# A graph layer with tensor-product messages: coefficients in pairs of PSUM banks, wide products, node rows on ScalarE's queue

## Chip, cores, metric

One core of one Trainium2 chip. The metric is the device time of one execution in microseconds. There are three runs of the kernel before, and one profiled execution.

## The reference

```python
def reference(x, src, dst, edge_attr_9, w0, w1, w2, w3, w4):
    # x (100000, 128): 32 scalars and 32 three-vectors per node; 50000 edges, sorted by dst
    s = _tensor_product(x[src], edge_attr_9, [w0, w1, w2, w3, w4])   # (50000, 128)
    out = jax.ops.segment_sum(s, dst, num_segments=100000) / sqrt(10)
    y = x + out
    return (y - mean(y)) / sqrt(var(y) + 1e-5)                      # over the 128 features
```

`_tensor_product` sums five paths. Each multiplies the scalar or vector part of the gathered row with the degree 0, 1 or 2 part of the nine edge attributes through fixed 3j coefficients, and then mixes 32 channels with a 32x32 weight. As the kernel has it: five products of the transposed row (128 features by 512 edges) with coefficient tiles that are linear in the edge attributes, c = 0 to 4, and seven matmuls with 32-column weights.

## The kernel before

The edges are cut into NQ = 98 blocks of QE = 512, the nodes into NO = 98 tiles of 1024 (OT = 8 groups of 128 rows). The program is written out by hand, slot by slot, with no loop at run time: slot q handles edge block q and, LAG = 7 slots behind, node tile o = q - 7. Every engine has its own slot function (`pe_slot`, `dve_slot`, `act_slot`, `pool_slot`, `sp_slot`), its instructions run in the order written, and semaphores tie the engines together.

Edges. GpSimd gathers the rows x[src] of block q + 3 with four indirect transfers into one of WINS = 4 buffers `xg` (L499). TensorE transposes block q + 1 into the bank `xt_ps` (L524), ScalarE copies it to `xts` (L732). Harmonics (attributes split in three bf16 parts) come from a scratch in memory, two blocks at a time, into `ht` (L294, SP's queue). TensorE forms coefficient tile c of 512 columns in one of three banks, `c_ps[c % 3]` (L537), and VectorE multiplies: `prod[c] = xts * c_ps` (L677), in the order c = 2, 0, 1, 3, 4. Seven matmul groups ("mt", L590 and L593) mix channels into `mt_ps`, ScalarE copies to `mts` (L762), TensorE transposes back into a bank `m_ps` (L580), ScalarE copies to `mrow` (L750 a small cast of the node numbers, L751 the rows) and stores to the scratch `msg_scratch` (L773).

Nodes. As the edges are sorted, the messages of 128 nodes lie in a window of 128 rows, whose start was counted in the prologue. SP reads eight starts into registers (L793) and issues eight window loads (L803) for tile o + 3, then the load of the node rows of tile o + 2 into `xn` (L814), which waits for the add of two tiles earlier. GpSimd computes the local node numbers `dloc` (L513), VectorE a mask of zeros and ones (L722), TensorE 32 small matmuls mask x window into `agg_ps` ("aggregation", L552). VectorE adds the node rows, `ha_y = xn + agg_ps` (L686, tile o - 1), takes statistics (L606 and the small L614, L615, L620, L626), and after ScalarE's square root (`std`, L642) the reciprocal `rstd` (L631) and `nmr`, minus mean times reciprocal (L636). ScalarE applies both, 8 x 128 columns (L646, in parts of 3 and 5), and stores the tile from its queue (L767).

TensorE's order in a slot is: message transposes, mt, aggregation, c3 and c4, x-transposes of the next block, c2, c0, c1 of the next block. VectorE's is: add, product 2, `rstd`, product 0, `nmr`, product 1, statistics, product 3, small ones, product 4, one small one, mask, one small one. ScalarE's is: `std`, message copy, three applies, `mts`, store of the tile before, store of messages, five applies, `xts`.

A prologue of some 35 us loads tables and counts window starts. The adds run from 74.8 to 761.0 us. PE_TILES = 0, so everything that depends on `PE_TILES` being above zero isn't in the program.

## Time and profile before

| | |
|---|---|
| median of 3 runs | 775.57 us (773.11 to 776.35) |
| the profiled execution's own time | 775.89 us |
| its span | 774.1 us |
| VectorE, TensorE, ScalarE, GpSimd busy | 694.2, 549.5, 517.4, 430.9 us |
| moved by DMA | 216.78 MB, mean 280 GB/s |
| DMA queues, share of 16 engines' time | SP's (q1) 52.1%, ScalarE's (q10) 26.0%, GpSimd's (q0) 13.7% |

The span reaches from the first to the last instruction of the program. Busy times are unions over an engine's instructions. DMA share is the mean of what the core's 16 DMA engines were busy. "remote" in a wait means that the profile shows no releaser on this core, "issue" that the engine waited for nothing that the profile shows.

### The profile page before, as it was taken

To read this page: it belongs to the slowest core of one execution; us is meant where nothing else is said; L and a number is where in the kernel's file an instruction comes from. 1 tells how busy PE (TensorE), PEld (TensorE's weight loads), DVE (VectorE), ACT (ScalarE), POOL (GpSimd) and SP (SyncE) were. 2 spreads that over 40 slices of the span, in tenths; PEclk is the share of its full clock that TensorE was granted. 3 is DMA by queue.
4 is the path that set the end of the run, shared out by engine and by line. 5 is a ranking of instruction groups with operands and counts; after the bars stand their busy time and mean duration, and the time that the engine had idled before them with its cause. 6 is when DMAs were issued, how large, how long until landed. Compare 5 with 4: busy or idle time off the path is not lost.

```text
span 774.1 us, 20254 instructions
## 1 busy us (share of the span) xinstructions
PE 549.5 (71%) x5725; PEld 276.0 (36%) x5820; DVE 694.2 (90%) x2121; ACT 517.4 (67%) x1313; POOL 430.9 (56%) x502
## 2 busy tenths in 40 slices
PE   2788587777787767877777776877777787777431
PEld 1234243333443433433333343444333343433220
DVE  4599789989999999999899898999988999999863
ACT  1464477767777776777677675777767767766755
POOL 7675465656666656666646655666556656652000
PEclk9999899999999999999999998999999999999755
DMA  6258899999999999999999999999999999999884
GB/s 184 66 146 228 239 287 289 306 300 315 291 316 309 318 299 297 298 305 287 304 297 321 292 300 287 292 317 309 286 297 299 313 298 303 321 298 292 271 248 173
DMA packets 175151, 216.78 MB, mean 280 GB/s; under 512 B 25039, under 2 KB 129396, under 8 KB 175031
## 3 DMA queue, kind: packets, MB, share of 16 engines
q1 hardware_dynamic: 133814, 112.04, 52.1%
q10 hardware_dynamic: 28673, 77.64, 26.0%
q0 software_dynamic: 12544, 25.72, 13.7%
q8 instruction: 49, 0.80, 0.4%
q14 instruction: 71, 0.58, 0.3%
HBM read 134.82 MB, written 80.41 MB: 278 GB/s over the span
## 4 chain that ended last, share of the span: by engine, by line
DVE 26%; SPq 26%; DMA 22%; issue 13%; PE 6%; ACT 3%; another core or an unknown queue 2%; ACTq 0%; POOL 0%; DVEq 0%; POOLq 0%
SPq L803 21%; DVE prod L677 10%; DMA xn<-nodes_in 9%; DMA msg_scratch<-mrow 7%; DVE st L606 6%; DVE ha_y L686 5%; DMA ht<-harm_scratch 5%; SPq L793 3%; SPq L814 2%; PE c_ps L537 2%; ACT on L646 2%; PE agg_ps L382 2%; PE mt_ps L590 1%; PE mt_ps L593 1%
## 5 line engine op out<-in xcount | busy, mean ns | idle before, releaser
L499 POOL DMA_INDIRECT xg<-x,src_tab x392 | 407.5, 1039 | 146.0 <-issue 138.7
L646 ACT ACTIVATE on<-ha_y,nmr,rstd 128x128 f32<-128x128 f32 x784 | 322.1, 484 | 148.9 <-DVE nmr L636 116.8
L677 DVE TENSOR_TENSOR prod<-xts,c_ps 128x512 f32<-128x512 f32 x490 | 324.1, 667 | 23.8 <-remote 21.1
L537 PE MATMUL c_ps<-ht,gsel_sb 128*128 128x512 bf16 x395 | 143.6, 401 | 163.5 <-DMA ht<-harm_scratch 87.7
L606 DVE BATCH_NORM_STATS2 st<-ha_y 128x6 f32<-128x128 f32 x784 | 160.2, 274 | 0.0
L686 DVE TENSOR_TENSOR ha_y<-xn,agg_ps 128x1024 f32<-128x1024 f32 x98 | 118.7, 1211 | 18.1 <-DMA xn<-nodes_in 18.0
L552 PE MATMUL agg_ps<-win,mask 64*64 64x128 f32 x3136 | 112.8, 282 | 28.3 <-DVE ha_y L686 28.3
L552 PEld LDWEIGHTS agg_ps<-win,mask 64*64 64x64 f32 x3136 | 88.5, 137 | 113.0 <-issue 113.0
L537 PEld LDWEIGHTS c_ps<-ht,gsel_sb 128*128 128x128 bf16 x490 | 42.7, 98 | 234.1 <-DVE prod L677 112.5
L590 PE MATMUL mt_ps<-prod,w_sb 128*32 128x512 f32 x784 | 117.4, 674 | 1.0 <-DVE prod L677 1.0
L513 POOL TENSOR_TENSOR dloc<-win,node_base 128x8 f32<-128x8 f32 x98 | 20.0, 204 | 176.0 <-DMA win<-msg_scratch 161.4
L593 PE MATMUL mt_ps<-prod,w_sb 128*32 128x512 f32 x588 | 107.8, 626 | 0.0
L722 DVE TENSOR_TENSOR mask<-iota_f,dloc 128x512 f32<-128x512 f32 x98 | 66.8, 682 | 6.2 <-issue 4.2
L762 ACT COPY mts<-mt_ps 128x512 f32<-128x512 f32 x98 | 55.7, 569 | 16.7 <-PE mt_ps L593 16.6
L580 PE MATMUL m_ps<-cst_sb,mts 128*128 128x128 f32 x392 | 64.7, 292 | 2.1 <-issue 1.3
L732 ACT COPY xts<-xt_ps 128x512 f32<-128x512 f32 x98 | 55.8, 569 | 8.7 <-PE xt_ps L524 7.3
L524 PE MATMUL xt_ps<-cst_sb,xg 128*128 128x128 f32 x392 | 58.8, 273 | 0.0
L580 PEld LDWEIGHTS m_ps<-cst_sb,mts 128*128 128x128 f32 x392 | 53.1, 151 | 11.8 <-issue 5.9
L751 ACT COPY mrow<-m_ps 128x512 f32<-128x512 f32 x98 | 56.7, 579 | 0.0
L524 PEld LDWEIGHTS xt_ps<-cst_sb,xg 128*128 128x128 f32 x392 | 48.9, 141 | 9.4 <-issue 0.4
L593 PEld LDWEIGHTS mt_ps<-prod,w_sb 128*32 128x32 f32 x588 | 26.0, 119 | 70.7 <-issue 70.7
L750 ACT CAST mrow<-dst_tab 128x4 f32<-128x4 int32 x98 | 18.4, 187 | 33.8 <-PE m_ps L580 31.6
(67 smaller groups left out, 220.3 us busy)
## 6 DMA issues: line engine op xcount, KB each, us to landing
win<-msg_scratch SPq DMA_DIRECT2D x784, 64.5 KB
xn<-nodes_in SPq DMA_DIRECT2D x98, 512.0 KB
out<-on ACTq DMA_DIRECT2D x98, 512.0 KB
msg_scratch<-mrow ACTq DMA_DIRECT2D x98, 258.0 KB
xg<-x,src_tab POOLq DMA_INDIRECT x392
ht<-harm_scratch SPq DMA_DIRECT2D x48, 60.0 KB
...
```

Of the source, the lines that this page charges most:

```text
L499: pool.indirect_dma_start(out=xg[:, b, t, :], out_offset=None, in_=x[:, :], in_offset=bass.IndirectOffsetOnAxis(ap=src_tab[:, c:c + 1], ax ...
L524: last = nc.tensor.transpose(xt_ps[:, t * P:(t + 1) * P], xg[:, b, t, :], ident)
L537: nc.tensor.matmul(c_ps[c % 3][:, :], gsel_sb[:, c * P:(c + 1) * P], ht[:, s % WINS * QE:(s % WINS + 1) * QE], start=True, stop=True).then ...
L552: last = nc.tensor.matmul(agg_ps[c * CN:(c + 1) * CN, j, :], mask[b * WN:b * WN + NR // RT, ho, i, :], win[b * WN:b * WN + NR // RT, w, i, ...
L580: last = nc.tensor.transpose(m_ps[:, t * P:(t + 1) * P], mts[:, t * P:(t + 1) * P], perm)
L590: nc.tensor.matmul(mt_ps[c * MUL:(c + 1) * MUL, :], wc, prod[:, 1 - h, c, :], start=True, stop=(c == 0), tile_position=(0, c * MUL))
L593: last = nc.tensor.matmul(mt_ps[c * MUL:(c + 1) * MUL, :], w_sb[:, (1 + c) * MUL:(2 + c) * MUL], prod[:, 1 - h, 4, :], start=False, stop=T ...
L606: last = nc.vector.bn_stats(st[:, sl, j, :], yt[:, j, :])
L646: last = nc.scalar.activation(ot[:, j, :], yt[:, j, :], ACT.Identity, bias=nmr[:, sl, j:j + 1], scale=rstd[:, sl, j:j + 1])
L677: v.tensor_tensor(prod[:, h, c, :], xts[:, h, :], c_ps[c % 3][:, :], ALU.mult).then_inc(s_prod, 1)
L686: v.tensor_tensor(y[:, y1, PE_TILES:OT, :], xn[:, y1 * OT + PE_TILES:(y1 + 1) * OT, :], agg_ps[:, PE_TILES:OT, :], ALU.add).then_inc(s_yv, 1)
L803: sp.dma_start(win[:, w, i, :], rows).then_inc(s_win[w], 16)
```

## The change

- **Coefficients.** The three banks `c_ps` become two pairs of two banks. Slot by slot the pairs change roles: c2 and then c3, c4 use one, c0 and c1 the other. One semaphore step per group: 3 a slot instead of 5. VectorE multiplies c0 with c1, and c3 with c4, in one instruction of 2 x 512 columns, with `xts` repeated. Products: (2), (0, 1), (3, 4).
- **Banks.** `m_ps` is now the same bank as `xt_ps`. x-transposes wait for the message copy (`s_mc`), message transposes for the x copy (`s_xtc`).
- **TensorE's order:** mt, c3 and c4, message transposes, aggregation, x-transposes, c2, c0 and c1.
- **VectorE's order:** add, `rstd`, product 2, `nmr`, products 0 and 1, statistics, small ones, products 3 and 4, one small one, mask, one small one.
- **ScalarE's order:** `std`, load of node rows (moved here from SP), three applies, message copy, `mts`, stores, five applies, `xts`.
- **SP** reads sixteen window starts every second tile instead of eight each time.
- **Gathers:** XB = 8 buffers, seven blocks ahead instead of three.
- **Memory:** the output tiles `on` take the place of three prologue tables.

Left out of the diff: the semaphore arrays (eight `s_xg`), the count of `s_coef` in `harmonics_in` (3 (t - 3) + 3 instead of 5 (t - 3) + 5), and an edit in `pe_add_x`, which isn't in the program.

```diff
--- before.py
+++ after.py
@@ -29,6 +29,7 @@
 NO = 98
 LAG = 7
 WINS = 4
+XB = 8
 PE_TILES = 0
 STORED = 1
 ROW = P + 1
@@ -114,9 +115,9 @@
         dh = sb("dh", [P, DC + 1], I32)
         dhf = sb("dhf", [P, DC + 1])
         prev = sb("prev", [P, 1])
-        edges = sb("edges", [P, NB, NO])
-        upto = sb("upto", [P, NB, NO])
-        sel = sb("sel", [P, NB, NO])
+        search = sb("search_on", [P, max(3 * NB * NO, WINS * OT * P)])
+        edges, upto, sel = (search[:, i * NB * NO:(i + 1) * NB * NO].rearrange("p (b o) -> p b o", b=NB)
+                            for i in range(3))
         cut = sb("cut", [P, NB])
         less = sb("less", [P, DC])
         sign = sb("sign", [P, DC])
@@ -133,7 +134,7 @@
 
 
         idx = sb("idx", [P, WINS, QT], I32)
-        xg = sb("xg", [P, WINS, QT, P])
+        xg = sb("xg", [P, XB, QT, P])
         ht = sb("ht", [P, WINS * QE], BF16)
         xts = sb("xts", [P, 2, QE])
         prod = sb("prod", [P, 2, TERMS, QE])
@@ -145,7 +146,7 @@
         mask = sb("mask", [P, 2, OT, WN])
         xn = sb("xn", [P, WINS * OT, P])
         y = ha_y[:, 0:WINS * OT * P].rearrange("p (w j f) -> p w j f", w=WINS, j=OT)
-        on = sb("on", [P, WINS, OT, P])
+        on = search[:, 0:WINS * OT * P].rearrange("p (w j d) -> p w j d", w=WINS, j=OT)
         st = sb("st", [P, 2, OT, 6])
         dif = sb("dif", [P, OT])
         dq = sb("dq", [P, OT])
@@ -155,10 +156,10 @@
         rstd = sb("rstd", [P, 2, OT])
         nmr = sb("nmr", [P, 2, OT])
 
+        c_ps = [ps(f"c_ps{i}", [P, 2, QE]) for i in range(2)]
+        mt_ps = ps("mt_ps", [P, QE])
         xt_ps = ps("xt_ps", [P, QE])
-        c_ps = [ps(f"c_ps{i}", [P, QE]) for i in range(3)]
-        mt_ps = ps("mt_ps", [P, QE])
-        m_ps = ps("m_ps", [P, QE])
+        m_ps = xt_ps
         agg_ps = ps("agg_ps", [P, OT, P])
         pro_ps = agg_ps[:, OT - 1, :]
 
@@ -288,7 +289,7 @@
 
 
             k, r, first = t // AR, t % AR, t % WINS
-            need(sp, s_coef, 5 * (t - 3) + 5 if t >= WINS else 0)
+            need(sp, s_coef, 3 * (t - 3) + 3 if t >= WINS else 0)
             piece = next(i for i, cols in enumerate(PIECES) if (k + 1) * QE <= cols.stop)
             sp.wait_ge(s_hw[piece], 16 * PARTS)
             sp.dma_start(ht[0:PARTS * COEF, first * QE:(first + 2) * QE].rearrange("j (t c) -> j t c", t=2),
@@ -488,10 +489,10 @@
         def pool_gather(pool, q):
 
 
-            b = q % WINS
+            b = q % XB
             if q == 0:
                 pool.wait_ge(s_src, 16)
-            need(pool, s_xt, q + 1 - WINS)
+            need(pool, s_xt, q + 1 - XB)
             if q == E_FULL:
                 pool.wait_ge(s_tail, 16)
             for t in range(QT):
@@ -512,14 +513,15 @@
                 pool.wait_ge(s_win[w], 16 * NP * ((o + 1) // WINS + 1))
                 nc.gpsimd.tensor_tensor(dloc[0:NR, hn, :], win[0:NR, w, :, P], node_base[0:NR, first:first + OT],
                                         ALU.subtract).then_inc(s_dl, 1)
-            if q + 3 < NQ:
-                pool_gather(pool, q + 3)
+            if q + XB - 1 < NQ:
+                pool_gather(pool, q + XB - 1)
 
         def pe_transpose(pe, q0, s):
 
-            b = s % WINS
-            pe.wait_ge(s_xg[b], turns(q0, s, 16 * QT, WINS))
+            b = (q0 + s) % XB
+            pe.wait_ge(s_xg[b], 16 * QT * ((q0 + s) // XB + 1))
             need(pe, s_xtc, q0 + s)
+            need(pe, s_mc, q0 + s - 2)
             for t in range(QT):
                 last = nc.tensor.transpose(xt_ps[:, t * P:(t + 1) * P], xg[:, b, t, :], ident)
             last.then_inc(s_xt, 1)
@@ -527,15 +529,18 @@
         def pe_coef(pe, q0, s, blocks):
 
 
-            for c in blocks:
-                if c == 2 and (s % WINS) % 2 == 0:
-
-                    m = (q0 + s) // 2
-                    pe.wait_ge(s_ht[m % 2], 16 * (m // 2 + 1) + (16 * (2 * PARTS - 1) if m % 2 == 0 else 0))
-
-                need(pe, s_prod, 5 * (q0 + s) + (-1, 0, -4, 2, 3)[c])
-                nc.tensor.matmul(c_ps[c % 3][:, :], gsel_sb[:, c * P:(c + 1) * P],
-                                 ht[:, s % WINS * QE:(s % WINS + 1) * QE], start=True, stop=True).then_inc(s_coef, 1)
+            q, h = q0 + s, side(s)
+            if blocks[0] == 2 and (s % WINS) % 2 == 0:
+
+                m = q // 2
+                pe.wait_ge(s_ht[m % 2], 16 * (m // 2 + 1) + (16 * (2 * PARTS - 1) if m % 2 == 0 else 0))
+
+            need(pe, s_prod, 3 * q + {2: -1, 0: 0, 3: 1}[blocks[0]])
+            pair = c_ps[1 - h if blocks[0] == 0 else h]
+            for i, c in enumerate(blocks):
+                last = nc.tensor.matmul(pair[:, i, :], gsel_sb[:, c * P:(c + 1) * P],
+                                        ht[:, s % WINS * QE:(s % WINS + 1) * QE], start=True, stop=True)
+            last.then_inc(s_coef, 1)
 
         def pe_aggregate(pe, o):
 
@@ -593,13 +591,24 @@
                     last = nc.tensor.matmul(mt_ps[c * MUL:(c + 1) * MUL, :], w_sb[:, (1 + c) * MUL:(2 + c) * MUL],
                                             prod[:, 1 - h, 4, :], start=False, stop=True, tile_position=(0, c * MUL))
                 last.then_inc(s_mt, 1)
-            if node:
-                pe_aggregate(pe, q - LAG)
             if exists(at, s, NQ):
                 pe_coef(pe, q0, s, (3, 4))
+            if exists(at, s - 2, NQ):
+
+                pe.wait_ge(s_mtc, q - 1)
+                need(pe, s_mc, q - 2)
+                pe.wait_ge(s_xtc, min(q + 1, NQ))
+                for t in range(QT):
+                    last = nc.tensor.transpose(m_ps[:, t * P:(t + 1) * P], mts[:, t * P:(t + 1) * P], perm)
+                last.then_inc(s_m, 1)
+            if node:
+                if PE_TILES:
+                    pe_add_x(pe, q - LAG)
+                pe_aggregate(pe, q - LAG)
             if exists(at, s + 1, NQ):
                 pe_transpose(pe, q0, s + 1)
-                pe_coef(pe, q0, s + 1, (2, 0, 1))
+                pe_coef(pe, q0, s + 1, (2,))
+                pe_coef(pe, q0, s + 1, (0, 1))
 
         def ln_stats(yt, sl, tiles):
             for j in tiles:
@@ -668,13 +677,15 @@
             norm = nodes and exists(at, s - LAG - 2, NO)
             more, stats = nodes and exists(at, s - LAG + 1, NO), nodes and exists(at, s - LAG - 1, NO)
 
-            def product(c):
+            def product(c, n):
                 if c == 2:
 
                     dve.wait_ge(s_xtc, q + 1)
                     need(dve, s_mt, q - 1)
-                dve.wait_ge(s_coef, 5 * q + (2, 3, 1, 4, 5)[c])
-                v.tensor_tensor(prod[:, h, c, :], xts[:, h, :], c_ps[c % 3][:, :], ALU.mult).then_inc(s_prod, 1)
+                dve.wait_ge(s_coef, 3 * q + {2: 1, 0: 2, 3: 3}[c])
+                pair = c_ps[1 - h if c == 0 else h]
+                v.tensor_tensor(prod[:, h, c:c + n, :], xts[:, h, :].unsqueeze(1).to_broadcast([P, n, QE]),
+                                pair[:, 0:n, :], ALU.mult).then_inc(s_prod, 1)
 
             if stats:
 
@@ -685,16 +696,14 @@
                     dve.wait_ge(s_xn[y1], loaded(p))
                     v.tensor_tensor(y[:, y1, PE_TILES:OT, :], xn[:, y1 * OT + PE_TILES:(y1 + 1) * OT, :],
                                     agg_ps[:, PE_TILES:OT, :], ALU.add).then_inc(s_yv, 1)
-            if edge:
-                product(2)
             if norm:
                 ln_scale(dve, o % 2, o - 2)
             if edge:
-                product(0)
+                product(2, 1)
             if norm:
                 ln_shift(dve, o % 2, o - 2)
             if edge:
-                product(1)
+                product(0, 2)
             if stats:
 
                 if PE_TILES < OT:
@@ -702,12 +711,10 @@
                 if PE_TILES:
                     dve.wait_ge(s_y, o)
                 ln_stats(y[:, y1, :, :], p % 2, range(OT)).then_inc(s_st, 1)
-            if edge:
-                product(3)
             if stats:
                 ln_parts(dve, p % 2, p)
             if edge:
-                product(4)
+                product(3, 2)
             if stats:
                 ln_square(dve, p)
             if more:
@@ -727,7 +734,7 @@
 
         def act_transposed(act, q0, s):
 
-            need(act, s_prod, 5 * (q0 + s - 1))
+            need(act, s_prod, 3 * (q0 + s - 1))
             act.wait_ge(s_xt, q0 + s + 1)
             nc.scalar.copy(xts[:, side(s), :], xt_ps[:, :]).then_inc(s_xtc, 1)
 
@@ -742,6 +749,30 @@
             if norm:
                 n2, y2 = o - 2, (o - 2) % WINS
                 ln_std(act, n2)
+            if nodes and exists(at, s - LAG - 1, NO) and PE_TILES:
+
+                p, y1 = o - 1, (o - 1) % WINS
+                need(act, s_norm, p - 3)
+                for j in range(0, PE_TILES, OT // 2):
+                    end = min(j + OT // 2, PE_TILES)
+                    act.wait_ge(s_agg, 2 * p + 1 + j // (OT // 2))
+                    last = nc.scalar.copy(y[:, y1, j:end, :], agg_ps[:, j:end, :])
+                last.then_inc(s_y, 1)
+            if nodes and exists(at, s - LAG + 2, NO):
+
+                xo = (o + 2) % WINS
+                if PE_TILES:
+                    need(act, s_agg, 2 * o - 2)
+                if PE_TILES < OT:
+                    need(act, s_yv, o - 1)
+                act.dma_start(xn[:, xo * OT:(xo + 1) * OT, :].rearrange("p j d -> p (j d)"),
+                              nodes_in[(o + 2) * P:(o + 3) * P, :]).then_inc(s_xn[xo], 16)
+            if norm:
+
+                if n2 >= WINS:
+                    act.wait_ge(s_out[y2], 16 * (n2 // WINS))
+                act.wait_ge(s_nm, n2 + 1)
+                ln_apply(on[:, y2, :, :], y[:, y2, :, :], o % 2, range(0, 3))
             if exists(at, s - 2, NQ):
 
                 act.wait_ge(s_m, q - 1)
@@ -749,12 +780,6 @@
                 act.wait_ge(s_dst, 32)
                 nc.scalar.copy(mrow[:, h, :, P], dst_tab[:, (q - 2) * QT:(q - 1) * QT])
                 nc.scalar.copy(mrow[:, h, :, 0:P], m_ps[:, :].rearrange("p (t f) -> p t f", f=P)).then_inc(s_mc, 1)
-            if norm:
-
-                if n2 >= WINS:
-                    act.wait_ge(s_out[y2], 16 * (n2 // WINS))
-                act.wait_ge(s_nm, n2 + 1)
-                ln_apply(on[:, y2, :, :], y[:, y2, :, :], o % 2, range(0, 3))
             if exists(at, s - 1, NQ):
 
                 need(act, s_m, q - 1)
@@ -774,15 +799,10 @@
                               mrow[:, h, :, :].rearrange("p t d -> p (t d)")).then_inc(s_ms[h], 16)
             if norm:
                 ln_apply(on[:, y2, :, :], y[:, y2, :, :], o % 2, range(3, OT)).then_inc(s_norm, 1)
-            if nodes and exists(at, s - LAG, NO) and PE_TILES:
-
-                need(act, s_norm, o - 3)
-                for j in range(0, PE_TILES, OT // 2):
-                    act.wait_ge(s_agg, 2 * o + 1 + j // (OT // 2))
-                    last = nc.scalar.copy(y[:, o % WINS, j:j + OT // 2, :], agg_ps[:, j:j + OT // 2, :])
-                last.then_inc(s_y, 1)
             if exists(at, s + 1, NQ):
                 act_transposed(act, q0, s + 1)
+
+        los = []
 
         def sp_slot(sp, q0, s, at, nodes):
 
@@ -790,29 +810,22 @@
             o = q - LAG
             if nodes and exists(at, s - LAG + 3, NO):
                 w = (o + 3) % WINS
-                _, los = nc.values_load_multi_w_load_instructions(
-                    lo_row[0:1, (o + 3) * NP:(o + 4) * NP], engines=[mybir.EngineType.SP], min_val=0,
-                    max_val=N_EDGES, skip_runtime_bounds_check_because="a sum of a histogram of N_EDGES edges")
+                if (o + 3) % 2 == 0:
+                    _, los[:] = nc.values_load_multi_w_load_instructions(
+                        lo_row[0:1, (o + 3) * NP:(o + 5) * NP], engines=[mybir.EngineType.SP], min_val=0,
+                        max_val=N_EDGES, skip_runtime_bounds_check_because="a sum of a histogram of N_EDGES edges")
+                first = (o + 3) % 2 * NP
 
                 for t in (q - 3, q - 4):
                     sp.wait_ge(s_ms[t % 2], 16 * (min(t, NQ - 2 + t % 2) // 2 + 1))
                 need(sp, s_agg, 2 * o)
                 for i in range(NP):
-                    rows = msg_d[bass.ds(los[i] + (P - WE), 2 * WE), :]
+                    rows = msg_d[bass.ds(los[first + i] + (P - WE), 2 * WE), :]
                     if RT > 1:
                         sp.dma_start(win[:, w, i, :], rows).then_inc(s_win[w], 16)
                     else:
                         sp.dma_start(win[0:WE, w, 2 * i:2 * i + 2, :],
                                      rows.rearrange("(t p) d -> p t d", p=WE)).then_inc(s_win[w], 16)
-            if nodes and exists(at, s - LAG + 2, NO):
-
-                xo = (o + 2) % WINS
-                if PE_TILES:
-                    need(sp, s_agg, 2 * o - 2)
-                if PE_TILES < OT:
-                    need(sp, s_yv, o - 1)
-                sp.dma_start(xn[:, xo * OT:(xo + 1) * OT, :].rearrange("p j d -> p (j d)"),
-                             nodes_in[(o + 2) * P:(o + 3) * P, :]).then_inc(s_xn[xo], 16)
             if exists(at, s + 3, NQ) and s % 2:
                 harmonics_in(sp, q + 3)
             if q in (2, 3, 5, 6):
@@ -984,8 +997,8 @@
             prologue_pool(pool)
             pool_gather(pool, 0)
             tables_pool(pool)
-            pool_gather(pool, 1)
-            pool_gather(pool, 2)
+            for q in range(1, XB - 1):
+                pool_gather(pool, q)
             straight(pool, pool_slot, False, 0, SHARED)
 
             def slow():
```

## Rows read from the trace of the kernel before

**Rows 1.** Page, part 1: busy us, share of span, instructions.
```profile
PE 549.5 (71%) x5725; PEld 276.0 (36%) x5820; DVE 694.2 (90%) x2121; ACT 517.4 (67%) x1313; POOL 430.9 (56%) x502
```

**Rows 2.** Instructions of L686 that start or run between 116 and 720.5 us.
```profile
L686 DVE TENSOR_TENSOR ha_y<-xn,agg_ps x86: 1202/1208/1223, 116.1 to 719.8; 128x1024 f32<-128x1024 f32 x86
```

**Rows 3.** Timeline of VectorE in one slot: start us, us, engine, line.
```profile
406.75 1.21 DVE L686 TENSOR_TENSOR ha_y<-xn,agg_ps 128x1024 f32<-128x1024 f32 x1
...
407.88 0.68 DVE L677 TENSOR_TENSOR prod<-xts,c_ps 128x512 f32<-128x512 f32 x1
408.48 0.19 DVE L631 RECIPROCAL rstd<-std 128x8 f32<-128x8 f32 x1
...
413.48 1.21 DVE L686 TENSOR_TENSOR ha_y<-xn,agg_ps 128x1024 f32<-128x1024 f32 x1
```

**Rows 4.** Waits of VectorE, 100 to 700 us: us, times, longest.
```profile
DVE prod L677 <- remote: 17.8, 13, 2.5
DVE ha_y L686 <- DMA xn<-nodes_in: 8.6, 8, 1.4
```

**Rows 5.** Timeline of TensorE, a good slot and one after a wait.
```profile
406.90 1.07 PE L590 MATMUL mt_ps<-prod,w_sb 128*32 128x512 f32 x8
...
408.75 1.11 PE L552 MATMUL agg_ps<-win,mask 64*64 64x128 f32 x32
...
434.79 0.82 PE L537 MATMUL c_ps<-ht,gsel_sb 128*128 128x512 bf16 x3 [3.76 <-DMA ht<-harm_scratch]
...
440.75 0.38 PE L537 MATMUL c_ps<-ht,gsel_sb 128*128 128x512 bf16 x1 [0.16 <-issue]
```

**Rows 6.** Waits of SP's queue, 100 to 700 us.
```profile
SPq L814 <- DVE ha_y L686: 3.6, 11, 0.5
```

**Rows 7.** Counts and first and last starts: node-row loads to 215.3, adds to 195.
```profile
L814 SPq DMA_DIRECT2D xn<-nodes_in x21: 422/444/1155, 66.7 to 215.1; - x21
...
L686 DVE TENSOR_TENSOR ha_y<-xn,agg_ps x17: 1202/1209/1222, 74.8 to 194.3; 128x1024 f32<-128x1024 f32 x17
```

**Rows 8.** SP: eight windows in its timeline; loads and register reads (min/median/max).
```profile
408.09 5.22 SPq L803 DMA_DIRECT2D win<-msg_scratch  x8
...
L814 SPq DMA_DIRECT2D xn<-nodes_in x84: 339/426/1842, 109.5 to 698.1; - x84
...
L793 SPq TENSOR_LOAD <-lo_row x14: 530/740/2557, 400.7 to 493.2; - x14
```

**Rows 9.** Windows: engines' busy us, granted clock, DMA share, GB/s.
```profile
100.00:700.00 600.00, 454.12 (x4910) 230.46 (x4997) 573.29 (x1775) 428.77 (x1101) 364.72 (x422) 0.96 0.99 302
...
409.00:413.00 4.00, 2.41 (x40) 1.58 (x34) 4.00 (x17) 3.60 (x10) 2.75 (x4) 1.00 1.01 360
428.00:430.00 2.00, 2.00 (x42) 0.99 (x36) 2.00 (x6) 0.36 (x1) 1.50 (x2) 1.00 1.01 163
```

**Rows 10.** Timeline of ScalarE in the same slot.
```profile
407.15 0.58 ACT L751 COPY mrow<-m_ps 128x512 f32<-128x512 f32 x1
409.40 0.49 ACT L646 ACTIVATE on<-ha_y,nmr,rstd 128x128 f32<-128x128 f32 x1 [1.67 <-DVE nmr L636]
...
413.60 0.30 ACT L642 ACTIVATE std<-tot,eps_sb 128x8 f32<-128x8 f32 x1
```

**Rows 11.** Gathers of GpSimd up to 63 us.
```profile
L499 POOL DMA_INDIRECT xg<-x,src_tab x36: 994/1000/2260, 4.3 to 58.6; - x36
```

**Rows 12.** Timeline of GpSimd from 60 to 70 us.
```profile
63.55 0.21 POOL L513 TENSOR_TENSOR dloc<-win,node_base 128x8 f32<-128x8 f32 x1 [2.65 <-DMA win<-msg_scratch]
...
68.36 1.00 POOL L499 DMA_INDIRECT xg<-x,src_tab  x1 [0.30 <-issue]
```

**Rows 13.** Masks up to 70 us, adds up to 94 us.
```profile
L722 DVE TENSOR_TENSOR mask<-iota_f,dloc x1: 681/681/681, 68.8 to 68.8; 128x512 f32<-128x512 f32 x1
...
L686 DVE TENSOR_TENSOR ha_y<-xn,agg_ps x3: 1214/1221/1222, 74.8 to 93.2; 128x1024 f32<-128x1024 f32 x3
```

**Rows 14.** Waits from 720 us to the end.
```profile
DVE ha_y L686 <- DMA xn<-nodes_in: 8.2, 5, 2.8
```

More of the change, by code:

```diff
@@ L195, in build @@
         s_lod = sem("s_lod")
-        s_xg = [sem(f"s_xg{i}") for i in range(WINS)]
+        s_xg = [sem(f"s_xg{i}") for i in range(XB)]
         s_ht = [sem(f"s_ht{i}") for i in range(2)]
@@ L565, in pe_add_x @@
             for j in range(0, PE_TILES, OT // 2):
-                nc.tensor.matmul(agg_ps[:, j:j + OT // 2, :], ident, xn[:, xo + j:xo + j + OT // 2, :], start=True,
-                                 stop=True, skip_group_check=True)
+                end = min(j + OT // 2, PE_TILES)
+                nc.tensor.matmul(agg_ps[:, j:end, :], ident, xn[:, xo + j:xo + end, :], start=True, stop=True,
+                                 skip_group_check=True)
         def pe_slot(pe, q0, s, at, nodes):
@@ L573, in pe_slot @@
             if at + s == 0:
-                pe_coef(pe, 0, 0, (2, 0, 1))
-            if exists(at, s - 2, NQ):
-                pe.wait_ge(s_mtc, q - 1)
-                need(pe, s_mc, q - 2)
-                for t in range(QT):
-                    last = nc.tensor.transpose(m_ps[:, t * P:(t + 1) * P], mts[:, t * P:(t + 1) * P], perm)
-                last.then_inc(s_m, 1)
-            if node and PE_TILES:
-                pe_add_x(pe, q - LAG)
+                pe_coef(pe, 0, 0, (2,))
+                pe_coef(pe, 0, 0, (0, 1))
             if exists(at, s - 1, NQ):
-                pe.wait_ge(s_prod, 5 * q)
+                pe.wait_ge(s_prod, 3 * q)
                 need(pe, s_mtc, q - 1)
@@ L744, in act_slot @@
                 ln_std(act, n2)
+            if nodes and exists(at, s - LAG - 1, NO) and PE_TILES:
+                p, y1 = o - 1, (o - 1) % WINS
+                need(act, s_norm, p - 3)
+                for j in range(0, PE_TILES, OT // 2):
+                    end = min(j + OT // 2, PE_TILES)
+                    act.wait_ge(s_agg, 2 * p + 1 + j // (OT // 2))
[14 more added lines that the diff above has]
+                ln_apply(on[:, y2, :, :], y[:, y2, :, :], o % 2, range(0, 3))
             if exists(at, s - 2, NQ):
```

## The prediction, made before the change was run

> **What bounds the kernel now.** I read the page's busy shares first, then the starts of one instruction that runs once per tile, one slot line by line, the waits, SP's queue, and last the DMA. A slot is one pass of every engine's loop: 512 edges and one tile of 1024 nodes.
>
> VectorE is busy for 90% of the span, more than any other engine [rows 1]. The pace comes from the add of node rows (L686), once a slot: 86 starts from 116.1 to 719.8 us [rows 2], 603.7/85 = 7.10 us a slot. One undisturbed slot, from the add at 406.75 to the add at 413.48, lasts 6.73 [rows 3]; no VectorE instruction in it has an idle time before it. So 7.10 is 6.73 of back-to-back VectorE work and 0.37 of stall and drift, 31 us over 85 slots.
>
> The stalls are of two kinds [rows 4]: 17.8 us ahead of a product, 8.6 us ahead of the add, for its node rows. How the first arises is seen on TensorE: it waits 3.76 us for the harmonics load, starts c2/c0/c1 at 434.79, then has message transposes, mt and the aggregation to do, and reaches c3 at 440.75, 6 us on; in a good slot mt begins at 406.90 and the aggregation at 408.75 [rows 5]. VectorE has meanwhile run out of work. Both late things, harmonics and node rows, come from SP's queue, and SP is late without waiting: the largest of its waits sums to 3.6 us in 600 [rows 6]. The 21st node-row load is issued at 215.1 us, and all it asks is that the 17th add be done, which began at 194.3 [rows 7]: 19 us behind what it waits for. Each slot SP issues eight windows (5.22 us of the 6.73), one node-row load (426 ns, up to 1842) and half a harmonics load, and reads eight registers (740 ns, up to 2557) [rows 8]: 5.2 + 0.4 + 0.2 + 0.7 = 6.5 with nothing between them. SP is full.
>
> Behind SP stand the DMA engines: share 0.99 and 302 GB/s over 600 us [rows 9]. 302 x 600 over 85 slots is 2.13 MB a slot; a slot of 6.63 us would want 321 GB/s. But the rate isn't flat: 360 GB/s while results and messages are stored, 163 GB/s where SP's queue goes over from windows to node rows, both at full share [rows 9]. A full share is not a full pipe. That is the open point of this forecast.
>
> **Wide products (VectorE).** Five products of 512 columns become 512 + 1024 + 1024. Durations overlap (0.68 us long, 0.60 from start to next start [rows 3]), so I count starts: 5 x 0.60 = 3.00. A 1024-column product isn't in the trace. The nearest row is the add, SBUF and PSUM in, SBUF out, 1024 columns: 1.13 from its start to the next [rows 3]. New: 0.60 + 2 x 1.13 = 2.86, 0.14 less. By durations (0.68 against the add's 1.21) each pair would save 0.15, 0.30 in all: the upper bound. The lower is zero, if two banks and a repeated operand cost back the overhead. I take 0.10, near the starts. New VectorE slot: 6.63.
> The starts show that two narrow products cost 1.20 and a wide instruction 1.13. The Trainium skill (VectorE: DVE Perf Modes, "The TRN2 errata") has a fixed cost paid once per instruction, about 151 cycles at 0.96 GHz for such an add; by it each pair saves 0.16 us, 0.31 a slot, 28 us over 91 slots. The trace doesn't bear out so much, because most of that cost already lies under the neighbour.
>
> **c3/c4 ahead of the aggregation (TensorE).** In us from the add's start: the last product ends at about -0.7 (a mask follows it). c0/c1 of the next slot then run to about 0.1, mt (1.85 [rows 5]) to 2.0. c3/c4 follow at once, as product 2 has ended at 1.8; they are there at 2.6 and wanted at about 4.8, behind the statistics. Message transposes to 3.3, aggregation (1.11 [rows 5]) to 4.4, next x-transposes to 5.0, c2 to 5.4, then it waits for the last product at 5.95. TensorE keeps half a us. After a late harmonics load c3 comes at least 1.1 us sooner. The aggregation is 1.3 us later, wanted only at 6.63.
>
> **One bank for both kinds of transposes.** x-transposes now wait for ScalarE's message copy, message transposes for ScalarE's x copy, which is long done. Cost zero, as long as the copy ends ahead of 4.4.
>
> **ScalarE.** The message copy (0.58, some 0.7 with its cast) moves behind the wait for nmr and three applies. nmr itself comes earlier, the reciprocal now standing ahead of product 2: 1.13 + 0.19 + 0.60 [rows 3], so the first apply at 2.1 instead of 2.65 (409.40 - 406.75 [rows 10, 3]). From first apply to the end of std is 4.50 [rows 10], with the copy 5.2. It ends at 7.3; the next reciprocal wants it at 6.63 + 1.13 = 7.76. Slack 0.45. The copy ends near 4.0. Queued behind a late nmr are now the message copy, the store of messages and, through the bank, the x-transposes. Zero while the slack lasts.
>
> **Node rows on ScalarE's queue.** The issue (426 ns, 1842 at most [rows 8]) lies in the 1.67 us in which ScalarE waits for nmr [rows 10]: zero. Its own wait, an add two slots old, is met. SP loses 0.4 and half of 0.7: from 6.5 to 5.7, under VectorE's 6.63, so it catches up, and loads are issued when their conditions allow. Harmonics no longer stand behind node rows. Both kinds of stall lose their cause; the bytes stay.
>
> **Eight gather buffers.** None of the stalls in [rows 4] hangs on a gather: zero in the steady state. At the start they cost: ahead of the first dloc GpSimd issues 36 gathers now [rows 11] and 52 after. 52 x 1.30 (1.00 and 0.30 [rows 12]) + 4.3 + 2 for iotas = 74, against 63.55 [rows 12]. The first mask comes at 68.8 [rows 13], so it moves to 74.3, +5.5. Later dlocs come every 5.5 us, while slots take 9.2 there ((93.2 - 74.8)/2 [rows 13]), so it is made up within two or three tiles. Bounds -3 (earlier node rows) and +5.5; I take +2.
>
> **Tail.** From 720 us on VectorE waits 8.2 us for node rows [rows 14]. Those go, but windows then bound six tiles at SP's pace. -7, bounds -3 and -12.
>
> **Sum**, against the profiled execution's own 775.9 us (span 774.1; the median is 775.6, nearly the same). Steady: 0.10 of products and 0.25 of the 0.37 of stall, 7.10 to 6.75, 85 x 0.35 = -30. I leave 0.12 of stall because 321 GB/s is above the 302 held so far. Start +2, tail -7. 775.9 - 35 = 741. With every stall gone: 85 x 0.47 = -40, tail -12, start -3: 721. With half the stall left: 85 x 0.28 = -24, start +5, tail -4: 753. Its own range is 725 to 753.
>
> **Rivals.**
> (a) The transfers bind. Same bytes, same engines: at a share of 0.99 no slot goes under 0.99 x 7.10 = 7.03. For it: the share. Against: 360 GB/s where stores and windows run together [rows 9], which the change makes commoner. Steady -6, start +2, tail -5: 767. Between it and mine lie 753 to 771. The Trainium skill (DMA: Bandwidth & Descriptors, "Issuing engines are not separate DMA queues") states this rival: all issuers' transfers run on the same 16 engines, and a second issuer saves only issue time. But in the trace issue time is what SP is short of, so the rule doesn't decide here.
> (b) ScalarE's chain becomes the loop; slower. With three issues (xn, out, msg, 0.43 each by [rows 8]) in series with its work, 1.29 - 0.45 = 0.84 over: 7.47 a slot, +31, tail -7, start +2: 802. It decides from 0.92 us a slot in series (6.63 + 0.47 = 7.10). Against: the waits for nmr give such issues 1.67 us of cover. For it: push-back up to 1.8 us.
> (c) Nothing visible: stalls move from node rows to windows and the start's +5.5 stays: 772 to 779.
>
> **Chances.** Mine 0.53, (a) 0.23, (c) 0.10, (b) 0.14. Half a per cent (3.9 us) is about what can be told from no change: faster 0.76, same 0.10, slower 0.14. Range 725 to 769: mine and nearly all of (a), leaving (b) and (c) out.
>
> **What would show it.** Right: adds 6.65 to 6.8 apart; wide products 1.13 from start to next start; no wait for xn; SP waiting on semaphores; DMA near 320 GB/s. Wrong: adds 7.0 apart, share 1.0, waits on windows (a); reciprocals waiting for std, x-transposes for the message copy (b). A first mask later than 75 makes the start dearer.

## The result, and the profile after

The changed kernel takes 747.57 us (median of 4 runs, 747.39 to 747.70) against 775.96: ratio 0.9639, 95% interval 0.9611 to 0.9666, so faster by 28.4 us. 741 was predicted, with a range of 725 to 769. The profiled execution took 747.47 us, its span is 745.7, the one before 774.1.

The page's busy times, to be read against [rows 1]:

```profile
PE 531.4 (71%) x5726; PEld 254.8 (34%) x5820; DVE 687.9 (92%) x1925; ACT 516.2 (69%) x1313; POOL 434.8 (58%) x502
```

VectorE is down by 6.3 us, which is a quarter of the gain. The rest is idle time that is gone. The adds of node rows (now L697), as in [rows 2]:

```profile
L697 DVE TENSOR_TENSOR ha_y<-xn,agg_ps x86: 1205/1209/1220, 118.2 to 698.9; 128x1024 f32<-128x1024 f32 x86
```

580.7/85 = 6.83 us a slot against 7.10, and no idle time ahead of the add. Counted over the same adds, the span splits into three parts:

| stretch | before | after | measured | predicted |
|---|---|---|---|---|
| start to the sixth add | 116.1 | 118.2 | +2.1 | +2 |
| sixth to 91st add | 603.7 | 580.7 | -23.0 | -30 |
| from there to the end | 54.3 | 46.8 | -7.5 | -7 |

One slot of VectorE, all but the last small instruction (start us, duration us, engine, line), against [rows 3]:

```profile
405.25 1.21 DVE L697 TENSOR_TENSOR ha_y<-xn,agg_ps 128x1024 f32<-128x1024 f32 x1
406.38 0.19 DVE L640 RECIPROCAL rstd<-std 128x8 f32<-128x8 f32 x1
406.50 0.63 DVE L687 TENSOR_TENSOR prod<-xts,c_ps 128x512 f32<-128x512 f32 x1
407.05 0.15 DVE L645 SCALAR_TENSOR_TENSOR nmr<-both,rstd 128x8 f32<-128x8 f32 x1
407.13 1.21 DVE L687 TENSOR_TENSOR prod<-xts,c_ps 128x1024 f32<-128x1024 f32 x1
408.26 1.63 DVE L615 BATCH_NORM_STATS2 st<-ha_y 128x6 f32<-128x128 f32 x8
409.99 0.18 DVE L623 TENSOR_TENSOR both<-st 128x16 f32<-128x16 f32 x1
410.09 0.16 DVE L624 TENSOR_TENSOR dif<-st 128x8 f32<-128x8 f32 x1
410.17 1.21 DVE L687 TENSOR_TENSOR prod<-xts,c_ps 128x1024 f32<-128x1024 f32 x1
411.30 0.16 DVE L629 SCALAR_TENSOR_TENSOR dq<-dif 128x8 f32<-128x8 f32 x1
411.38 0.69 DVE L729 TENSOR_TENSOR mask<-iota_f,dloc 128x512 f32<-128x512 f32 x1
...
412.05 1.22 DVE L697 TENSOR_TENSOR ha_y<-xn,agg_ps 128x1024 f32<-128x1024 f32 x1
```

The adds are 6.80 apart, where the undisturbed slot before had 6.73. The slot of back-to-back work has become longer, not shorter. The wide products are what the forecast said: 1.13 us from each start to the next instruction's. But from the start of the statistics (408.26) to the small instruction that reads them (409.99) are 1.73 us. Before, a product followed the statistics:

```profile
409.82 1.63 DVE L606 BATCH_NORM_STATS2 st<-ha_y 128x6 f32<-128x128 f32 x8
411.37 0.67 DVE L677 TENSOR_TENSOR prod<-xts,c_ps 128x512 f32<-128x512 f32 x1
```

That is 1.55. So 0.18 us a slot goes by ahead of the instruction that reads the statistics (L623, which waits in the program for the semaphore of the last of them), and product 3 used to cover it. The wide products save 0.13 in this slot: all products take 2.81 us by their starts, and 2.94 in the slot of [rows 3].

SP's queue, against [rows 6], waits now, and in the main for the messages to be stored, which isn't its own lateness:

```profile
SPq L825 <- DMA msg_scratch<-mrow: 31.3, 43, 1.4
SPq L295 <- PE c_ps L541: 0.3, 1, 0.3
```

And the node-row loads (L768, now ScalarE's queue) to 215.3 us, against [rows 7]:

```profile
L768 ACTq DMA_DIRECT2D xn<-nodes_in x23: 346/347/2247, 60.9 to 214.0; - x23
```

23 loads are out by 214.0 us, with 20 adds started at that time; before, 21 loads were out at 215.1 us, with 20 adds started too. The DMA, against [rows 9], first over the steady stretch and then in two pieces of one slot (the last three columns are granted clock, DMA share, GB/s):

```profile
100.00:680.00 580.00, 438.29 (x4930) 210.50 (x5013) 570.46 (x1614) 429.33 (x1105) 355.09 (x410) 1.00 1.00 313
```

```profile
404.00:406.00 2.00, 1.38 (x10) 0.40 (x13) 2.00 (x5) 1.53 (x4) 0.81 (x2) 1.00 1.00 349
406.00:408.00 2.00, 1.90 (x16) 0.74 (x9) 2.00 (x5) 0.70 (x2) 1.62 (x2) 1.00 0.96 197
```

313 GB/s instead of 302, and a slot still has its slow piece, 197 GB/s where windows and node rows are read, and its fast one. The granted clock is 1.00 where it was 0.96 over the stretch of [rows 9]. That isn't where the time comes from: in sp_burden, below, it is 1.00 too, and the time is that of the kernel before. ScalarE, against [rows 10]:

```profile
405.36 0.30 ACT L651 ACTIVATE std<-tot,eps_sb 128x8 f32<-128x8 f32 x1
405.37 0.35 ACTq L768 DMA_DIRECT2D xn<-nodes_in  x1
407.30 1.26 ACT L655 ACTIVATE search_on<-ha_y,nmr,rstd 128x128 f32<-128x128 f32 x3 [1.63 <-DVE nmr L645]
```

The issue of the node rows (0.35 us) lies beneath `std` and inside the wait for nmr behind it, as forecast, and the first apply comes 2.05 us after the add. TensorE, against [rows 5]:

```profile
407.18 0.60 PE L541 MATMUL c_ps<-ht,gsel_sb 128*128 128x512 bf16 x2
407.62 0.60 PE L602 MATMUL xt_ps<-cst_sb,mts 128*128 128x128 f32 x4
408.15 1.11 PE L557 MATMUL agg_ps<-win,mask 64*64 64x128 f32 x32
```

c3/c4 start 1.93 us after the add (2.0 forecast), the aggregation at 2.9 (3.3). The first dloc of GpSimd, against [rows 12], and the adds up to 121 us, against [rows 13]:

```profile
77.75 0.22 POOL L514 TENSOR_TENSOR dloc<-win,node_base 128x8 f32<-128x8 f32 x1
```

```profile
L697 DVE TENSOR_TENSOR ha_y<-xn,agg_ps x6: 1206/1216/1220, 84.4 to 118.2; 128x1024 f32<-128x1024 f32 x6
```

The first add is 9.6 us late, the sixth 2.1.

### The profile page after: what moved, and what is told of

Same layout as the page of the kernel before. It is cut to its first block, busy times and chain, and to the rows that moved or that the text cites. A ratio compares the mean times of both kernels' runs of the same rounds, so it can differ in the third digit from the quotient of the medians.

```text
span 745.7 us, 20011 instructions
## 1 busy us (share of the span) xinstructions
PE 531.4 (71%) x5726; PEld 254.8 (34%) x5820; DVE 687.9 (92%) x1925; ACT 516.2 (69%) x1313; POOL 434.8 (58%) x502
## 4 chain that ended last, share of the span: by engine, by line
DVE 52%; issue 27%; POOL 8%; DMA 6%; SPq 4%; ACT 2%; PE 1%; ACTq 0%; POOLq 0%; DVEq 0%; another core or an unknown queue 0%
DVE prod L687 19%; DVE st L615 17%; POOL xg L500 7%; DVE ha_y L697 5%; SPq L825 3%; DMA msg_scratch<-mrow 3%; DMA win<-msg_scratch 3%; DVE rstd L640 2%; DVE both L623 2%; ACT search_on L655 2%; DVE tot L635 2%; DVE dq L629 2%; DVE mask L729 1%; DVE nmr L645 1%; DVE dif L624 1%
## 5 line engine op out<-in xcount | busy, mean ns | idle before, releaser
L655 ACT ACTIVATE search_on<-ha_y,nmr,rstd 128x128 f32<-128x128 f32 x784 | 322.1, 482 | 154.2 <-DVE nmr L645 116.9
L687 DVE TENSOR_TENSOR prod<-xts,c_ps 128x1024 f32<-128x1024 f32 (+1 forms) x294 | 299.0, 1022 | 2.4 <-PE c_ps L541 2.3
L541 PE MATMUL c_ps<-ht,gsel_sb 128*128 128x512 bf16 x396 | 120.4, 386 | 158.8 <-DVE prod L687 150.2
L541 PEld LDWEIGHTS c_ps<-ht,gsel_sb 128*128 128x128 bf16 x490 | 32.5, 97 | 263.8 <-DVE prod L687 255.5
L514 POOL TENSOR_TENSOR dloc<-win,node_base 128x8 f32<-128x8 f32 x98 | 28.8, 294 | 160.4 <-DMA win<-msg_scratch 148.8
L697 DVE TENSOR_TENSOR ha_y<-xn,agg_ps 128x1024 f32<-128x1024 f32 x98 | 118.8, 1212 | 0.3 <-PE agg_ps L557 0.3
L588 PE MATMUL mt_ps<-prod,w_sb 128*32 128x512 f32 x784 | 106.2, 614 | 3.1 <-DVE prod L687 3.1
L591 PE MATMUL mt_ps<-prod,w_sb 128*32 128x512 f32 x588 | 102.3, 597 | 0.0
L739 ACT COPY xts<-xt_ps 128x512 f32<-128x512 f32 x98 | 55.4, 565 | 6.6 <-PE xt_ps L526 6.6
L602 PE MATMUL xt_ps<-cst_sb,mts 128*128 128x128 f32 x392 | 59.4, 274 | 0.2 <-ACT mts L787 0.2
L782 ACT COPY mrow<-xt_ps 128x512 f32<-128x512 f32 x98 | 56.4, 575 | 0.0
L602 PEld LDWEIGHTS xt_ps<-cst_sb,mts 128*128 128x128 f32 x392 | 49.1, 141 | 21.0 <-issue 2.1
L651 ACT ACTIVATE std<-tot,eps_sb 128x8 f32<-128x8 f32 x98 | 29.4, 300 | 13.4 <-DVE tot L635 5.1
```

The costliest lines, as they stand in the source:

```text
L541: last = nc.tensor.matmul(pair[:, i, :], gsel_sb[:, c * P:(c + 1) * P], ht[:, s % WINS * QE:(s % WINS + 1) * QE], start=True, stop=True)
L588: nc.tensor.matmul(mt_ps[c * MUL:(c + 1) * MUL, :], wc, prod[:, 1 - h, c, :], start=True, stop=(c == 0), tile_position=(0, c * MUL))
L591: last = nc.tensor.matmul(mt_ps[c * MUL:(c + 1) * MUL, :], w_sb[:, (1 + c) * MUL:(2 + c) * MUL], prod[:, 1 - h, 4, :], start=False, stop=T ...
L602: last = nc.tensor.transpose(m_ps[:, t * P:(t + 1) * P], mts[:, t * P:(t + 1) * P], perm)
L655: last = nc.scalar.activation(ot[:, j, :], yt[:, j, :], ACT.Identity, bias=nmr[:, sl, j:j + 1], scale=rstd[:, sl, j:j + 1])
L687: v.tensor_tensor(prod[:, h, c:c + n, :], xts[:, h, :].unsqueeze(1).to_broadcast([P, n, QE]), pair[:, 0:n, :], ALU.mult).then_inc(s_prod, 1)
```

## Experiments

Twelve kernels were run, three rounds each beside the kernel before (its median was 773.8 to 777.9 us on these chips). The pace is the time from the sixth add to the 91st, over 85; every one of these slots has its edge block.

| run | median us | ratio (95%) | pace us |
|---|---|---|---|
| the change | 747.6 | 0.964 (0.961-0.967) | 6.83 |
| before_xn_on_act | 736.1 | 0.950 (0.943-0.957) | 6.75 |
| xn_on_sp | 771.5 | 0.998 (0.994-1.001) | 7.03 |
| stats_first | 730.6 | 0.943 (0.937-0.950) | 6.61 |
| four_buffers | 741.7 | 0.958 (0.951-0.965) | 6.82 |
| stats_four | 729.1 | 0.937 (0.933-0.941) | 6.66 |
| narrow | 760.3 | 0.976 (0.973-0.979) | 6.96 |
| c34_late | 749.0 | 0.962 (0.958-0.965) | 6.83 |
| half_stats | 726.7 | 0.932 (0.928-0.936) | 6.63 |
| sp_burden | 775.0 | 1.000 (0.996-1.004) | 7.07 |
| fixed_windows | 749.2 | 0.968 (0.960-0.976) | 6.85 |
| out_on_sp | 789.9 | 1.021 (1.012-1.030) | 7.24 |
| half_fixed | 683.2 | 0.878 (0.870-0.887) | 6.13 |

**The move of the node rows alone: before_xn_on_act.**

```diff
-                sp.dma_start(xn[...], nodes_in[...]).then_inc(s_xn[xo], 16)   # in sp_slot
+                act.dma_start(xn[...], nodes_in[...]).then_inc(s_xn[xo], 16)  # in act_slot, behind ln_std
```

> The kernel before with nothing but the load of node rows moved to ScalarE's queue, behind std. Theory (this move alone removes most stalls): adds 6.75 to 6.8 apart against 7.10, waits for node rows and ahead of products nearly gone, time 775.9 - 85 x 0.3 - 6 = about 744. Rival (it takes the wide products, the order and the move together): adds 6.95 to 7.05 apart, time 762 to 770.

Adds and waits of VectorE:

```profile
L686 DVE TENSOR_TENSOR ha_y<-xn,agg_ps x86: 1201/1207/1214, 113.6 to 687.5; 128x1024 f32<-128x1024 f32 x86
```

```profile
DVE mask L722 <- issue: 0.4, 1, 0.4
```

573.9/85 = 6.75 us a slot, and of the 26.4 us of waits on VectorE in [rows 4] 0.4 are left, with narrow products and the old order on every engine. This one move gives 38.8 us (736.1 against 774.9 for the kernel before beside it), more than the whole change, and ends 8 us below the 744 expected. Everything else in the change costs some 11 on balance. The runs below price its parts: the eight buffers cost 5.9, VectorE's order 17, and the wide products give back 12.7.

**The change without the move: xn_on_sp.**

```diff
-                act.dma_start(xn[...], nodes_in[...]).then_inc(s_xn[xo], 16)  # in act_slot
+                sp.dma_start(xn[...], nodes_in[...]).then_inc(s_xn[xo], 16)   # in sp_slot, behind the windows
```

> The changed kernel with the loads of node rows issued by SP again, everything else as changed. Theory (SP was full, the move of node rows is what took the stalls away): SP falls behind again, adds 7.0 or more apart on average with waits for node rows and harmonics, time 762 to 770. Rival 1 (the order on TensorE with c3/c4 ahead of the aggregation took the stalls away, SP's lateness alone is harmless): adds 6.85 apart, time within 3 us of 747.6. Rival 2 (the transfers set the pace in any case): no change either.

Adds, waits of VectorE, waits of SP:

```profile
L697 DVE TENSOR_TENSOR ha_y<-xn,agg_ps x86: 1205/1211/1222, 118.9 to 716.5; 128x1024 f32<-128x1024 f32 x86
```

```profile
DVE ha_y L697 <- DMA xn<-nodes_in: 7.4, 10, 1.5
DVE rstd L640 <- ACT std L651: 5.1, 5, 1.2
```

```profile
SPq L827 <- DVE ha_y L697: 2.8, 7, 1.0
SPq L295 <- PE c_ps L541: 1.5, 5, 0.4
```

The gain is gone, the slot is 597.6/85 = 7.03, and the waits for node rows are back. SP waits for 4.3 us in 580, as little as before the change. 771.5 lies 1.5 us above the range expected.

**SP's time, or the order of transfers in the queue? fixed_windows, sp_burden, out_on_sp.**

```diff
# fixed_windows, on top of xn_on_sp: no register reads
-                    rows = msg_d[bass.ds(los[first + i] + (P - WE), 2 * WE), :]
+                    rows = msg_d[(first + i) * 63 + P - WE:(first + i) * 63 + P + WE, :]
# sp_burden, on top of the change: two transfers of 4 bytes a slot
+                for i in range(2):
+                    n = 2 * (o + 3) + i
+                    sp.dma_start(tiny_d[0:1, n:n + 1], lo_row[0:1, n:n + 1]).then_inc(s_tiny, 16)
# out_on_sp, on top of the change
-                act.dma_start(out[...], on[...]).then_inc(s_out[y3], 16)
+                sp.dma_start(out[...], on[...]).then_inc(s_out[y3], 16)       # behind the windows
```

> As xn_on_sp, node rows on SP's queue, but the windows start at constants close to the real starts, so SP reads no registers and computes no addresses: the same bytes in the same order with 1.0 to 1.3 us less of SP's work a slot. The sums of messages are taken over the wrong edges. Theory (SP's issue time was short): adds 6.81 to 6.85 apart, 748 to 752. Rival (the order of transfers in the queue): adds stay 7.0 apart, 768 to 773.

```profile
L697 DVE TENSOR_TENSOR ha_y<-xn,agg_ps x86: 1206/1216/1221, 119.0 to 701.1; 128x1024 f32<-128x1024 f32 x86
```

```profile
SPq L812 <- DMA msg_scratch<-mrow: 55.4, 51, 2.5
```

With node rows on SP's queue, behind the windows as before, the pace is 6.85 as soon as SP reads no registers, and SP waits 55.4 us for messages. The order in the queue does no harm. What was saved is in the main the reads: the window issues themselves became longer, a median of 462 ns against 333 in xn_on_sp.

> The changed kernel with two more loads and stores of four bytes on SP's queue ahead of each tile's windows, into a scratch that nothing reads: SP's issue work grows by about 0.9 us a slot, twice what the node-row load took, and no bytes to speak of. Theory (SP's issue time is what was short): SP falls behind, adds 7.0 or more apart, 762 to 775. Rival (the order of transfers in SP's queue is what was wrong, its issue time is not): adds 6.85 apart, within 4 us of 747.6.

```profile
L699 DVE TENSOR_TENSOR ha_y<-xn,agg_ps x86: 1205/1215/1220, 119.0 to 719.6; 128x1024 f32<-128x1024 f32 x86
```

```profile
L826 SPq DMA_DIRECT2D tiny_scratch<-lo_row x162: 214/251/329, 105.6 to 674.4; - x162
```

```profile
SPq L297 <- PE c_ps L543: 0.4, 1, 0.4
```

Two transfers of 4 bytes take the whole gain away: 600.6/85 = 7.07 a slot, and SP waits 0.4 us in 580, where it waited 31.6. The bytes are next to nothing; what was added is SP's issues, 0.25 us each and not the 0.45 expected.

> The changed kernel, but the store of the results is issued by SP behind the windows, instead of by ScalarE: SP carries one 512 KB issue a slot as before the change, only another one. Theory (SP's issue time): like xn_on_sp, 765 to 775. Rival (node rows behind windows in one queue are the trouble): about as the changed kernel, 746 to 752.

A store in place of the load: 7.24 a slot, so the gain is lost again, whichever transfer SP gets. The time lies 15 us above the range expected, and the store is 18 us dearer there than the load (789.9 against 771.5). SP's register reads, sixteen values each:

```profile
L808 SPq TENSOR_LOAD <-lo_row x40: 1175/2608/3093, 101.6 to 671.7; - x40
```

In xn_on_sp their median is 1207 ns. That is 0.70 us a slot more, and the slots of the two runs differ by 0.21, so the read by itself can account for the difference. Why a read takes longer with the store on SP's queue stays open.

**VectorE's order: stats_first.**

```diff
-            if edge:
-                product(0, 2)
             if stats:
                 ...
                 ln_stats(y[:, y1, :, :], p % 2, range(OT)).then_inc(s_st, 1)
+            if edge:
+                product(0, 2)
             if stats:
                 ln_parts(dve, p % 2, p)
```

> The changed kernel with VectorE's statistics moved ahead of the wide product of c0 and c1, so that a product lies between the statistics and the small instruction that reads them. Theory (VectorE's order sets the slot): the 0.19 us gap between the end of the statistics and the next instruction closes, adds 6.62 us apart instead of 6.81, time 747.6 - 90 x 0.19 = about 731. Rival (the transfers bind, share 1.00 at 313 GB/s): a slot of 6.62 would want 322 GB/s, so adds stay near 6.8, waits for windows or node rows come up, time 745 to 748.

The timeline of the place, and the adds:

```profile
399.88 0.16 DVE L623 TENSOR_TENSOR both<-st 128x16 f32<-128x16 f32 x1
...
403.80 1.63 DVE L615 BATCH_NORM_STATS2 st<-ha_y 128x6 f32<-128x128 f32 x8
405.36 1.20 DVE L687 TENSOR_TENSOR prod<-xts,c_ps 128x1024 f32<-128x1024 f32 x1
406.48 0.16 DVE L623 TENSOR_TENSOR both<-st 128x16 f32<-128x16 f32 x1
```

```profile
L697 DVE TENSOR_TENSOR ha_y<-xn,agg_ps x86: 1201/1207/1217, 117.6 to 679.5; 128x1024 f32<-128x1024 f32 x86
```

From the statistics to the next instruction 1.56 us again, from one L623 to the next 6.60, the slot 561.9/85 = 6.61, time 730.6. The theory had 6.62 and 731. The rival (transfers at their limit) had 745 and falls.

**Width of the products: narrow.**

```diff
-                v.tensor_tensor(prod[:, h, c:c + n, :], xts[...].to_broadcast([P, n, QE]), pair[:, 0:n, :], ALU.mult)
+                for i in range(n):
+                    last = v.tensor_tensor(prod[:, h, c + i, :], xts[:, h, :], pair[:, i, :], ALU.mult)
```

> The changed kernel with each wide product written as two of 512 columns, order and waits as changed. Theory (only the gaps between starts count): each pair costs 1.20 instead of 1.13, slot 6.81 + 0.14 = 6.95, time 747.6 + 12 = about 760. Rival (each instruction pays its whole fixed cost, 0.15 a pair): slot 7.11, time about 774. Rival 2 (the start and the transfers hide it): 748 to 752.

```profile
L698 DVE TENSOR_TENSOR ha_y<-xn,agg_ps x86: 1205/1216/1221, 119.4 to 710.7; 128x1024 f32<-128x1024 f32 x86
```

591.3/85 = 6.96: narrow products cost 0.13 a slot and 12.7 us. Starts, not durations, priced them.

**TensorE's order: c34_late.**

```diff
-            if exists(at, s, NQ):                # ahead of the message transposes
-                pe_coef(pe, q0, s, (3, 4))
+            if exists(at, s, NQ):                # behind pe_aggregate
+                pe_coef(pe, q0, s, (3, 4))
```

> The changed kernel with c3/c4 behind the message transposes and the aggregation again. Theory (with node rows and harmonics on time the order on TensorE is worth nothing, because c3/c4 are wanted 2 us later than they are ready): ready at 4.4 us after the add instead of 2.6, wanted at 4.9: time within 3 us of 747.6. Rival (the early c3/c4 is what removed the waits ahead of products): such waits come back, 755 to 765.

749.0 against 747.6, the same pace. With everything on time this order is worth nothing that shows.

**Depth of the gathers: four_buffers, and both repairs: stats_four.**

```diff
-XB = 8
+XB = 4
```

> The changed kernel with four gather buffers instead of eight, so three blocks ahead. Theory (the depth does nothing in the steady state and costs at the start): first dloc at about 64 us instead of 77.8, adds 6.81 apart as before, but the fifth add is held by windows as much as by dloc, so 1 to 5 us faster: 743 to 747. Rival (the deeper prefetch fed the steady state): gathers late, TensorE waiting for them, 750 to 756.

The dlocs (min/median/max, then first and last start):

```profile
L514 POOL TENSOR_TENSOR dloc<-win,node_base x98: 199/219/771, 66.2 to 720.7; 128x8 f32<-128x8 f32 x98
```

First dloc 66.2 instead of 77.8 us, 741.7 us, the pace unchanged. Eight buffers do nothing that shows but fill the start: 5.9 us, 0.9 more than the most that was expected.

> The changed kernel with both repairs: statistics ahead of the wide product of c0 and c1, and four gather buffers. Theory (the two act in different places, the steady slot and the start): gains add up, 747.6 - 17 - 6 = 724 to 726. Rival (the faster start only lets the transfers fall behind sooner, or the shallow prefetch fails at the shorter slot): 730 or more.

Waits of VectorE, 100 to 680 us:

```profile
DVE mask L729 <- issue: 2.6, 4, 1.3
DVE rstd L640 <- ACT std L651: 1.5, 1, 1.5
```

729.1 us, 0.9371 of before: the shortest time of a kernel here that does the whole computation. stats_first had 0.9432 with an interval that overlaps. The expectation was missed by 3 us, on the good side of its rival: the gains don't add up in full. In the traces the sixth add comes 4.8 us earlier than in stats_first (112.8 against 117.6), and the 85 slots take 4.0 us more (6.66 against 6.61). These are the 4.1 us of waits above; stats_first has none. What brings them stays open.

**What comes next: half_stats, half_fixed.**

```diff
# half_stats, on top of stats_four
-                ln_stats(y[:, y1, :, :], p % 2, range(OT)).then_inc(s_st, 1)
+                ln_stats(y[:, y1, :, :], p % 2, range(OT // 2)).then_inc(s_st, 1)
# half_fixed: half_stats, with the windows of fixed_windows
```

> As stats_four, but statistics are taken for four of eight groups, so half of the tile is normalised with constants; this leaves VectorE out as the bound and shows what comes next. VectorE's slot is 6.58 - 0.8 = 5.8. Theory (TensorE's, ScalarE's and SP's loops are 5.2 to 6.0, and the transfers have no floor above 6.2): adds 6.0 to 6.3 apart, about 335 GB/s or more, time 675 to 700. Rival (the transfers bind close by, at 325 GB/s): adds 6.5 apart, waits for windows and messages, time 715 to 724.

In both kernels the statistics' buffer is filled with ones once, at the start; both compute the wrong result.

```profile
100.00:680.00 580.00, 461.20 (x5084) 224.33 (x5172) 520.89 (x1316) 437.38 (x1137) 383.70 (x427) 0.98 1.01 323
```

```profile
SPq L295 <- remote: 3.4, 6, 0.7
SPq L295 <- PE c_ps L542: 2.0, 5, 0.6
SPq L826 <- DMA msg_scratch<-mrow: 0.8, 2, 0.6
```

Missed, and by the rival too: 6.63 a slot, 726.7 us, although VectorE had 0.8 us less to do. By itself this reads as the rival's limit of the transfers, 323 GB/s at a share of 1.01. But SP waits 6.2 us in 580 here, that is hardly ever.

> As half_stats (statistics for four of eight groups), and the windows start at constants, as in fixed_windows, so the sums are over the wrong edges too. Neither VectorE nor SP's issue time can bind. Theory (the 6.60 us slot of half_stats is SP's, which never waited there): adds 6.3 apart or less, time 695 to 710. Rival (6.60 is the transfers' own floor, 323 GB/s): adds 6.55 to 6.6 apart, SP waiting on semaphores or pushed back, time 720 to 728.

```profile
100.00:640.00 540.00, 455.80 (x5130) 219.51 (x5215) 522.51 (x1320) 438.19 (x1148) 375.52 (x428) 1.00 1.06 349
```

With SP relieved too the slot is 6.13, the time 683.2 us (12 below the range expected), and the same 16 engines move 349 GB/s, at a share of 1.06. So 6.63 was SP's limit, and the transfers' is at 6.13 or below. What sets 6.13 no run tells. In stats_first VectorE, never idle, needs 6.61, and SP still waits 17.2 us in 580: the two limits lie close together there, and a next step has to relieve both.

## Why the prediction came out

- **SP was full, its lateness made the stalls:** right, and the experiments show it from three sides (move work away from it, relieve it, burden it). The bill for it was too low. Before, it hardly waited (4.9 us in 600), so its work took all but the whole 7.10 us of a slot and not 6.5; after, it waits 31.6 us in 580, 0.37 a slot, so its work takes 6.46 and not 5.7. What the bill left out are in the main the gaps between its instructions, and it took half a read (0.35 us) off where 0.14 went. SP stayed much nearer to VectorE's slot than forecast.
- **The stalls:** 0.25 of 0.37 us a slot were to go; 0.34 went. After the change the pace of 6.83 stands 0.03 above the undisturbed slot. The reason for leaving 0.12, that 321 GB/s was above what had been held, did not apply: stats_first holds 323 with no wait of VectorE.
- **Wide products:** 0.10 taken, 0.13 measured (narrow); by the starts [rows 3] it was 0.14. The step down from that was not needed.
- **VectorE's slot of 6.63:** wrong, and with it the sign of adds 6.65 to 6.8 us apart, as they come at 6.83. It is 6.80. The step that failed is the term for VectorE, which counted only the width of the products. The change also took the product out from between the statistics and the instruction that reads them, and the forecast gave that no price. It costs 0.18 us a slot by the starts; putting one product back between them gives 17 us and a slot of 6.61. This accounts for the difference between the -30 predicted for the steady stretch and the -23 measured: 0.17 more on VectorE, 0.09 less in stalls, 85 x 0.08 = 7. The two errors have opposite signs, 14 us and 8, so that 747.6 lies as near to 741 as it does is in part luck.
- **Start, +2:** +2.1, and both bounds were met at once. In four_buffers the sixth add begins at 112.8, so the rest of the change brings the start 3.3 us forward from 116.1 (the bound was 3), and the depth puts it back by 5.4 to 118.2 (the bound was 5.5). One figure in it was off: the first dloc came at 77.8 us, not 74, so 52 gathers took more than 1.30 us each, and the first mask at 78.0, past the 75 that was named as the sign of a dearer start. The add that it belongs to was 9.6 us late; the sixth had made up all but 2.1.
- **ScalarE, one bank, TensorE:** right. First apply at 2.05 us (2.1), c3/c4 at 1.93 (2.0), no wait of VectorE on either engine between 100 and 680 us. "c3 sooner after a late harmonics load" was right and without use: harmonics are no longer late.
- **Tail, -7:** -7.5, and from the move of the node rows: the stretch behind the 91st add is 47.6 us in before_xn_on_act and 53.3 in xn_on_sp.
- **Rival (a), the transfers bind at 7.03:** fallen. The share was 0.99 at 302 GB/s before, 1.00 at 313 after (320 had been the sign), and 1.06 at 349 in half_fixed. The rule of the Trainium skill that stated it (DMA: Bandwidth & Descriptors, "Issuing engines are not separate DMA queues") says that a second issuer saves only issue time. The runs agree that time of the issuer is what was saved; here this was worth 38.8 us, because the issuer was the bound.
- **Rival (b)**, ScalarE's chain: did not come up; the longest issue of node rows in the steady stretch was 385 ns.
